# Normalising the attention probabilities of two of four heads on ScalarE instead of GpSimd

## The edit

In a unit, ScalarE now forms probs for heads 0 and 1 as two copies (128 x 128 each) scaled by the reciprocal of the row sum, and GpSimd's tensor_tensor covers heads 2 and 3 only (128 x 256). The copies stand in ScalarE's list after the exponentials and the rotary work of slot k and ahead of the high-half copies of slot k-1's entries. ScalarE waits for the reciprocals (s_summed) and for the transposes of two units before; TensorE's transposes and the exponentials of two units later wait for both halves.

```diff
+ACT_HEADS = 2
@@ TensorE, transposed(k)
                 pe.wait_ge(s_normalized, k + 1)
+                pe.wait_ge(s_normalized_act, k + 1)
@@ ScalarE, slot k
                     if k >= 2:
                         act.wait_ge(s_normalized, k - 1)
+                        act.wait_ge(s_normalized_act, k - 1)
                     for j in range(4):
                         last = A(exps[:, k % 2, j, :], score[k % 2][:, j * P:(j + 1) * P], ACT.Exp,
                                  bias=neg_max[:, k % 2, j:j + 1], accum_out=row_sum[:, k % 2, j:j + 1])
...
+                if 0 <= k < UNITS:
+                    act.wait_ge(s_summed, k + 1)
+                    if k >= 2:
+                        act.wait_ge(s_probs_t, k - 1)
+                    for j in range(ACT_HEADS):
+                        last = A(probs[:, k % 2, j, :], exps[:, k % 2, j, :], ACT.Copy,
+                                 scale=inv_sum[:, k % 2, j:j + 1])
+                    last.then_inc(s_normalized_act, 1)
                 for e in RING.get(k - 1, ()):
@@ GpSimd, slot k
-                    Q.tensor_tensor(probs[:, k % 2], exps[:, k % 2],
-                                    inv_sum[:, k % 2, :].unsqueeze(2).to_broadcast([P, 4, P]), ALU.mult
-                                    ).then_inc(s_normalized, 1)
+                    Q.tensor_tensor(probs[:, k % 2, ACT_HEADS:], exps[:, k % 2, ACT_HEADS:],
+                                    inv_sum[:, k % 2, ACT_HEADS:].unsqueeze(2).to_broadcast([P, 4 - ACT_HEADS, P]),
+                                    ALU.mult).then_inc(s_normalized, 1)
```

More of the change, by code:

```diff
@@ L312, in layer_kernel @@
         s_normalized = sem("normalized")
+        s_normalized_act = sem("normalized_act")
         s_probs_t = sem("probs_t")
```

## What the kernel has to compute

```python
h = _layernorm(x) * (1 + ca) + sa
q, k, v = h @ Wq + bq, h @ Wk + bk, h @ Wv + bv      # 16, 4 and 4 heads of 128
q, k = _rope(q), _rope(k)
scores = einsum('bhqd,bhkd->bhqk', q, k) / sqrt(HD)
scores = where((j <= i) & (i - j <= 64), scores, -inf)
weights = softmax(scores)                             # normalised here
x = x + ga * (einsum('bhqk,bhkd->bhqd', weights, v) @ Wo + bo)
h = _layernorm(x) * (1 + cb) + sb
x = x + gb * experts(h)                               # top 2 of 8, silu(h@w1)*(h@w3)@w2
```

## The kernel as it stood

| | before |
|---|---|
| median of 3 runs | 779.38 us |
| span of the profiled execution | 779.1 us |
| DVE busy | 573.1 us, 74% |
| PE busy | 593.0 us, 76% |
| ACT busy | 447.6 us, 57% |
| POOL busy | 416.4 us, 53% |
| 64 units run | from about 59 to 495 us |
| busy in each 100 us from 60 to 460 us | DVE 91 to 92, PE 78 to 87, ACT 67 to 79, POOL 72 to 77 us |

### Profiler output for the unedited kernel

How to read it: one execution, slowest core, us unless ns; L and a number is a source line. 1 busy time by engine, 2 the same in 40 slices (tenths; PEclk the granted TensorE clock), 3 DMA queues, 4 the chain that set the end, 5 groups by cost and what they waited for, 6 DMA issues and landing times.

```text
span 779.1 us, 13645 instructions
## 1 busy us (share of the span) xinstructions
PE 593.0 (76%) x4211; PEld 398.1 (51%) x4245; DVE 573.1 (74%) x945; ACT 447.6 (57%) x1095; POOL 416.4 (53%) x336
## 2 busy tenths in 40 slices
PE   3946998799896777898876897620599999999900
PEld 3423665466574555575554575420366666666600
DVE  5788999889989999989999977998333333333336
ACT  3757788788696667697665676663133333333331
POOL 1477678787586678588777662475022222222224
PEclk9978899999999999999998799855799999999975
DMA  8710020000010001110000035563111111111163
GB/s 327 229 42 1 1 55 1 1 1 1 13 36 1 1 15 41 24 33 1 1 28 29 1 109 190 167 222 104 55 49 51 53 52 48 53 52 52 45 189 134
DMA packets 35061, 48.93 MB, mean 63 GB/s; under 512 B 5309, under 2 KB 26175, under 8 KB 34752
## 3 DMA queue, kind: packets, MB, share of 16 engines
q1 hardware_dynamic: 31600, 39.85, 16.3%
q0 software_dynamic: 3408, 8.41, 3.0%
HBM read 32.63 MB, written 12.60 MB: 58 GB/s over the span
## 4 chain that ended last, share of the span: by engine, by line
DVE 35%; PE 33%; ACT 12%; issue 9%; POOL 3%; DMA 3%; SPq 3%; POOLq 0%; ACTq 0%; DVEq 0%
ACT exps L840 8%; DVE q_s L1112 6%; DVE neg_max L1174 4%; DVE arot L1079 3%; PE score L511 3%; PE o_ps L511 3%; PE o_ps L512 3%; PE o_ps L513 3%; PE t_ps L725 2%; PE score L512 2%; PE score L513 2%; PE y L511 2%; PE y L512 2%; PE y L513 2%; POOL routed L1351 2%
## 5 line engine op out<-in xcount | busy, mean ns | idle before, releaser
L840 ACT ACTIVATE exps<-score,neg_max 128x128 f32<-128x128 f32 x256 | 90.6, 367 | 102.6 <-DVE neg_max L1174 102.6
L1375 POOL TENSOR_TENSOR zrot<-zrot,sin_s 128x512 f32<-128x512 f32 x80 | 122.1, 1535 | 23.1 <-ACT zrot L818 23.1
L1366 POOL TENSOR_TENSOR probs<-exps,inv_sum 128x512 f32<-128x512 f32 x64 | 88.1, 1377 | 72.9 <-DVE inv_sum L1207 72.8
L1414 POOL DMA_INDIRECT results<-q_s,hT x39 | 38.4, 985 | 160.1 <-ACT q_s L917 160.1
L1361 POOL TENSOR_TENSOR arot<-arot,zrot 128x512 f32<-128x512 f32 x65 | 86.2, 1328 | 50.2 <-DVE arot L1079 48.9
L511 PE MATMUL ring<-hT,region 128*128 128x512 f16 x160 | 65.8, 411 | 55.8 <-DVE arot L1079 49.2
L672 PE MATMUL y<-region,att 128*128 128x256 f16 x768 | 100.6, 284 | 2.0 <-DVE att L1198 2.0
L672 PEld LDWEIGHTS y<-region,att 128*128 128x128 f16 x768 | 78.4, 102 | 14.5 <-DVE att L1198 2.3
L911 ACT ACTIVATE q_s<-t_ps 128x512 f16<-128x512 f32 x39 | 23.3, 597 | 103.0 <-PE t_ps L725 102.9
L1302 DVE SCALAR_TENSOR_TENSOR q_s<-y,q_s 128x512 f32<-128x512 f32 x39 | 27.0, 691 | 60.9 <-PE y L513 60.9
L1287 DVE TENSOR_TENSOR q_s<-t_ps,q_s 128x512 f16<-128x512 f32 x39 | 27.0, 692 | 60.6 <-ACT q_s L911 60.6
(11 more groups left out here) (205 smaller groups left out, 1705.1 us busy)
## 6 DMA issues: line engine op xcount, KB each, us to landing
hT<-routed SPq DMA_DIRECT2D x39, 128.5 KB, 2.0
region<-results SPq DMA_DIRECT2D x16, 256.0 KB, 5.7
region<-region SPq DMA_DIRECT2D x12, 256.0 KB, 4.3
stage<-in_w SPq DMA_DIRECT2D x6, 512.0 KB, 5.0
hT<-in_w SPq DMA_DIRECT2D x6, 512.0 KB, 5.3
arot<-in_w SPq DMA_DIRECT2D x6, 512.0 KB, 3.7
q_s<-in_w SPq DMA_DIRECT2D x6, 512.0 KB, 4.3
x_s<-in_x SPq DMA_DIRECT2D x4, 512.0 KB, 7.1
```

The lines of the kernel that those rows point to most:

```text
L840: last = A(exps[:, k % 2, j, :], score[k % 2][:, j * P:(j + 1) * P], ACT.Exp, bias=neg_max[:, k % 2, j:j + 1], accum_out=row_sum[:, k % 2, ...
L1366: Q.tensor_tensor(probs[:, k % 2], exps[:, k % 2], inv_sum[:, k % 2, :].unsqueeze(2).to_broadcast([P, 4, P]), ALU.mult).then_inc(s_normali ...
L1375: Q.tensor_tensor(z, z, sin_s[:, half * 512:(half + 1) * 512], ALU.mult).then_inc(s_turned, 1)
```

## A guess before measuring

The prediction took VectorE as the fullest engine in the attention units, with TensorE or ScalarE the limit in some. It summed 779.4 - 13.5 + 5 to about 771 us, with 8 chances in 10 of 762 to 783.

## Timing with the edit

The kernel now needs 0.99% less time.

The changed kernel took 772.00 us (median of 4 runs, 771.93 to 772.16), the kernel before 778.88 us beside it (776.49 to 780.1). The ratio is 0.9901 with a 95% interval of 0.9877 to 0.9925, so it is faster by about 1%.

A forecast was written before the change was run, and what follows sets the result against it.

The forecast's parts named there:

- Turns at SBUF: Attention units: VectorE and GpSimd alternate at SBUF, so the 1.40 us normalisation costs VectorE about 0.9 us where a second SBUF-to-SBUF operation follows.
- How much shorter the normalisation gets: GpSimd's normalisation in each attention unit: halved, it should take 0.5 to 0.7 us less.
- VectorE released 0.45 us sooner: VectorE after the reciprocals in an attention unit: the halved normalisation lets it go on some 0.45 us earlier.
- In how many units it counts: The earlier release lies on the path that sets the end in about 30 of 64 attention units: 13.5 us less.
- The cost of the copies: Two added ScalarE copies a unit, 0.5 to 0.7 us; about 5 us more, from units with no or short row-maximum wait.
- the plain addition of gain and cost: Whole kernel: 13.5 us of gain and 5 us of cost simply combined, 779.4 - 13.5 + 5, about 771 us.
- ScalarE's waits for the row maximum: ScalarE ahead of the exponentials, 102.6 us idle in 56 of 64 units: these waits absorb the copies in most units.
- The transposes of the probabilities: TensorE's transposes come nearly a unit after the normalisation and don't wait; no time was put on them.
- The route to the other side: ScalarE, late with high halves and pT, limits half the units: 19 us more, less 9 us gained, 789 us; slower 0.20.

## Afterwards

### Why the prediction was right

**The main cause.** The attention runs as 64 units. In each, once the reciprocals of the row sums are there, GpSimd's normalisation (the multiplication that forms probs) reads SBUF, and a VectorE operation with two SBUF inputs that begins inside it is held until it ends; about half of the units have such an operation. Halving that normalisation took 0.43 us off it (1.40 to 0.97 us) and the same 0.43 us off VectorE's held operation (1.53 to 1.10 us), and in 29 units the whole unit became 0.3 to 0.5 us shorter (a unit's length is the time from the start of its reciprocal to that of the next). With three of four heads moved to ScalarE the two took 0.76 and 0.89 us. With GpSimd's operation halved and no copies made, so that two heads stay unnormalised, the kernel took 763.8 us; with the copies made and GpSimd's operation left whole, it took 786.2; the kernel before took 780.8 us beside both. The change is the two together, 772.0 against 778.9 us beside it.

**Turns at SBUF: right, and now shown.** The prediction read the 1.53 us of VectorE's second low half (the subtraction that forms the low part of a float16 pair) as waiting for the normalisation's end. It ended 0.55 us after it, by the rows, not 0.58. A memset of 0.52 us put behind each halved normalisation kept GpSimd as occupied as before the change, and the kernel took 771.1 us all the same; the held operation stayed at 1.10 us. In that kernel a VectorE operation with two SBUF inputs that began 0.22 us into a memset took 0.69 us, the shortest of its kind, so writing doesn't hold it. In the kernel before, the seven VectorE operations with one input in PSUM that began first inside a normalisation (arot<-ring) took their usual 0.75 us. This is what the Trainium skill states ("SBUF — State Buffer", section "Who interferes with whom"): a VectorE instruction with two SBUF inputs contends with a GpSimd instruction that reads SBUF and not with one that only writes it. This case's traces agree, with 1.53 against 1.10 us when the reading is halved and 0.69 us inside a memset.

**How much shorter the normalisation gets: a little less than predicted.** The prediction said 0.5 to 0.7 us less for the half. It was 0.43: the shortest of them took 1.04 us for 128x512, 0.61 for 128x256 and 0.40 for 128x128, so 0.43 us per 256 columns and about 0.18 us that doesn't shrink. The 1.40 us from which the prediction halved is longer than 1.04 because it includes time in which the normalisation itself stood behind VectorE's first low half. The term that the sum used, VectorE released 0.45 us sooner, was within 0.03 us.

**In how many units it counts: too few.** The prediction took 30 of the 64 units and 13.5 us, an estimate and not a count. It read such stalls throughout from the mean of the q_s low halves, 1.114 us, which two operations of 4.5 us raise; their median is the plain 0.66 us. In the trace of the kernel before, 31 VectorE operations that began first inside a normalisation took about 1.5 us, and 34 units became 0.3 to 0.5 us shorter with the half alone. Leaving out four units in which other GpSimd work collides with VectorE and moves the length by up to 2.9 us either way, the half alone gained 17.8 us. In the change 29 units became that much shorter, and all shortenings together were 15.2 us.

**The cost of the copies: somewhat low, and a term missing.** They cost 0.30 us each, between the 0.25 and 0.37 of the prediction. It put their cost at 5 us, in the units where ScalarE doesn't wait for the row maximum and a few more. Made alone, they cost 6.1 us over the same 59 units. In the change thirteen units became over 0.2 us longer, and all the lengthenings were 7.4 us, of which 1.0 (unit 36) is there without the copies too.

The step that failed is the plain addition of gain and cost. In units such as unit 17 (counted from 0), the half alone gained 0.43 us and the copies alone cost nothing, but together only 0.15 us was left: the VectorE path, once shortened, met the lengthened ScalarE path. The sum put this at nothing. Over the 59 units the two parts alone sum to 17.8 - 6.1 = 11.7 us of gain, and the change has 7.8; ten units, unit 17 among them, lost 0.2 to 1.0 us each. The other four units would make the gap larger (16.4 against 9.9 us over all 63 lengths), but they move by themselves. The chain of waits of the changed kernel in unit 17 (start us, us, what):

```profile
173.08 0.11 ACT probs L865
173.19 0.18 issue
173.37 0.61 ACT q_s L886
173.99 0.52 ACT hT L886
174.51 0.49 ACT pT L830
175.00 0.02 issue
175.03 0.70 DVE pT L1203
```

The copies (probs) stand ahead of the high halves (q_s, hT) and of pT in ScalarE's list, so all of these come 0.6 us later. Here VectorE, which had finished early, waited 0.19 us for ScalarE's pT, and the chain runs through ScalarE. The total of that wait is no measure of the 3.9 us, though: it was 0.9 us in 2 waits before and 7.1 us in 14 after, but already 6.6 us in 10 with the copies alone, where nothing was gained. How the 3.9 us divides among the waits of the other units is not shown.

**The rest of the sum.** ScalarE's waits for the row maximum absorbed the copies in most units, as predicted: 102.6 us of idle time fell to 59.2. The transposes of the probabilities hardly waited, as predicted: TensorE's wait for probs was 1.2 us in all before and 1.1 after. That the predicted 771 us is so near to 772.0 is in part luck: by the parts taken alone the gain was 17.8 us where 13.5 was predicted and the cost 6.1 where 5 was, and the 3.9 us that the sum left out took back what the gain had more. The route to the other side, ScalarE as the limit in half the units, wasn't taken with two heads: thirteen of 59 units became longer by over 0.2 us. With three heads on ScalarE the lengthenings were 16.5 us against 20.3 of shortenings, and the kernel took 774.0 us.

### What to carry to other kernels

Where VectorE and GpSimd work side by side, look in the timeline for VectorE operations of one shape with two durations, and for a long one that ends about one plain duration after a GpSimd operation: the GpSimd operation's length is then on VectorE's path even though nobody waits for its result, and moving part of it to ScalarE can pay, here 7 us of 779. Price both sides by unit: the gain is the time taken off GpSimd's reading operation, in the units where VectorE has a second operation of two SBUF inputs; the cost is the new work, in the units where the receiving engine has no wait before its next step. Then take off something for units that change hands, since the two parts don't add up: here a third of the separately measured net gain (3.9 of 11.7 us) was lost to that.

### What the runs showed that was not expected

VectorE isn't always let in between two GpSimd operations. In the usual unit it runs when the normalisation ends and zrot's multiplication waits for it (1.72 us instead of 1.27). But in the kernel before, at one place, in unit 35, VectorE's residual addition stood through three GpSimd operations in a row and took 3.68 us (timeline of GpSimd and VectorE, start and duration):

```profile
301.27 1.28 POOL L1361 TENSOR_TENSOR arot<-arot,zrot 128x512 f32<-128x512 f32 x1
301.62 3.68 DVE L1124 TENSOR_TENSOR x_s<-x_s,xn 128x512 f32<-128x512 f32 x1
302.49 1.04 POOL L1366 TENSOR_TENSOR probs<-exps,inv_sum 128x512 f32<-128x512 f32 x1
303.49 1.26 POOL L1375 TENSOR_TENSOR zrot<-zrot,sin_s 128x512 f32<-128x512 f32 x1
```

Two q_s low halves of that kernel took 4.50 and 4.48 us in the same way, in units 50 and 52. At these places GpSimd comes late from issuing the scatter of the routed rows, and runs several operations one behind the other without a wait. In the changed kernel units 50, 51 and 52 are 1.4 us shorter, 1.7 us longer and 2.9 us shorter, far more than the 0.43 us that the normalisation lost; in units 49 to 52 together the change gained 2.0 us and the memset's kernel 3.2. The kernel with the copies and the whole normalisation gained 2.7 us in them, so such shifts come without the halving too; they are set apart from the change's effect for that reason. What decides whether VectorE gets in between was not tested and stays open.
